# Embedding pooling with the rows split into three bfloat16 pieces

**Profile.** The page is one execution under the profiler, slowest core; times in us unless marked ns, Lnnn a source line. Parts: engine busy times, 40 slices in busy tenths (PEclk is TensorE's granted clock), DMA queues, the critical chain, the costliest instruction groups (busy, mean ns, idle before and its releaser), DMA issues.

```text
span 839.1 us, 16151 instructions
## 1 busy us (share of the span) xinstructions
PE 699.0 (83%) x4040; PEld 616.5 (73%) x4041; DVE 503.3 (60%) x1845; ACT 341.9 (41%) x1204; POOL 410.5 (49%) x432
## 2 busy tenths in 40 slices
PE   0588778888898989898989898967987888878978
PEld 0587767878787878787878787845876767767766
DVE  7756745656556565656565555776665565656530
ACT  0011111111112121211121122179998999989991
POOL 6777777777777777777777777600000000000000
PEclk9995655555558575757576767696999999999999
DMA  5111111111111111111111111000000000000000
GB/s 146 27 27 25 25 27 27 25 27 26 27 26 28 26 26 27 25 25 27 27 27 25 25 27 26 18 27 1 1 1 0 0 0 0 0 0 0 2 1 0
DMA packets 15917, 17.24 MB, mean 21 GB/s; under 512 B 7888, under 2 KB 9056, under 8 KB 15725
## 3 DMA queue, kind: packets, MB, share of 16 engines
q0 software_dynamic: 13312, 13.66, 8.6%
q1 hardware_dynamic: 2580, 3.27, 1.4%
HBM read 16.88 MB, written 0.01 MB: 20 GB/s over the span
## 4 chain that ended last, share of the span: by engine, by line
PE 37%; ACT 26%; POOL 15%; issue 13%; DVE 4%; DVEq 2%; DMA 2%; POOLq 0%; ACTq 0%
PE ps L691 22%; ACT z L228 17%; POOL loop L331 14%; ACT z L219 5%; PE ps L646 3%; PE ps L657 3%; PE ps L661 3%; PE ps L673 2%; DVEq L185 2%; ACT loop L564 2%; DMA loop<-tables,idx_slot 1%; DVE loop L449 1%; PE ps L620 1%; PE ps L618 1%; PE ps L263 1%
## 5 line engine op out<-in xcount | busy, mean ns | idle before, releaser
L331 POOL DMA_INDIRECT loop<-tables,idx_slot x416 | 404.8, 973 | 129.1 <-issue 122.6
L691 PEld LDWEIGHTS ps<-loop 128*128 128x128 f32 x1612 | 305.3, 285 | 62.3 <-issue 54.8
L691 PE MATMUL ps<-loop 128*128 (+1 forms) x1612 | 323.6, 376 | 27.4 <-DVE loop L449 15.3
L449 DVE TENSOR_SCALAR loop<-iota_l,bag_base,seg 128x128 f32<-128x128 bf16 x806 | 233.1, 377 | 110.1 <-issue 56.8
L228 ACT COPY z<-ps 32x40 f32<-32x40 f32 (+1 forms) x768 | 172.7, 225 | 9.8
L263 PE MATMUL ps<-moving,still 128*128 128x208 f32 x512 | 112.3, 368 | 21.3 <-ACT z L228 16.1
L263 PEld LDWEIGHTS ps<-moving,still 128*128 128x128 f32 x512 | 98.6, 206 | 33.6 <-ACT z L228 19.3
L646 PE MATMUL ps<-z,wt 128*128 128x256 f32 x384 | 89.5, 385 | 2.4 <-issue 2.4
L424 DVE TENSOR_SCALAR ge_lo<-iota_l,lo_slot 128x128 bf16<-128x128 bf16 x432 | 87.2, 301 | 4.6 <-DVE lo_slot L419 4.6
L646 PEld LDWEIGHTS ps<-z,wt 128*128 128x128 f32 x384 | 74.0, 194 | 11.9 <-issue 2.9
L519 ACT COPY featT<-ps 128x1024 f32 (+1 forms) x27 | 27.3, 1012 | 133.4 <-PE ps L673 133.4
(11 more groups left out here) (73 smaller groups left out, 393.1 us busy)
## 6 DMA issues: line engine op xcount, KB each, us to landing
loop<-tables,idx_slot POOLq DMA_INDIRECT x416, 2.4
wt<-Wt SPq DMA_DIRECT2D x1, 1536.0 KB
z<-Wb SPq DMA_DIRECT2D x1, 512.0 KB
loop<-Wt SPq DMA_DIRECT2D x1, 512.0 KB, 3.7
featT<-idx SPq DMA_DIRECT2D x1, 208.0 KB, 2.6
featT<-off SPq DMA_DIRECT2D x1, 208.0 KB
out<-loop SPq DMA_DIRECT2D x8, 1.0 KB
x_sb<-xT SPq DMA_DIRECT2D x1, 104.0 KB
```

The lines of the kernel that those rows point to most:

```text
L331: g.indirect_dma_start(rows[:, par, k * D:(k + 1) * D], None, table_rows, bass.IndirectOffsetOnAxis(ap=idx_slot[:, par, k:k + 1], axis=0), ...
L449: last = v.tensor_scalar(member[:, s % 16, :], iota_l[:, :], bag_base[:, bass.ds(ks[s] * -1 + s, 1)], seg[:, par, bass.ds(ks[s], 1)], ALU. ...
L691: mm(ps[:, bass.ds(ks[s] * -D + (s * D + acc * BANK), D)], member[:, s % 16, :], rows[:, par, bass.ds(ks[s] * D, D)], start=False, stop=(s ...
```

**Starting point.**

| what | value |
|---|---|
| timed runs | 840.75, 841.37, 843.89 us (median 841.37) |
| span of the profiled execution | 839.1 us |
| busy in the span | PE 699.0, PEld 616.5, DVE 503.3, POOL 410.5, ACT 341.9 us |
| gathers (L331) | 416, first issued at 5.3 us, last at 535.7 us |
| 40 to 200 us | PE 131.91 of 160 us busy, DVE 98.24, POOL 121.76; granted PE clock 0.60 |
| 400 to 520 us | PE 111.06 of 120 us busy, DVE 71.17, POOL 91.51; granted PE clock 0.68 |
| 560 to 839 us | PE 228.74 of 279 us busy, ACT 245.78, DVE 153.49; granted PE clock 0.93 |

**Computes.**

```python
def _emb_bag_sum(table, idx, off):
    seg = jnp.searchsorted(off, jnp.arange(idx.shape[0]), side='right') - 1
    return jax.ops.segment_sum(table[idx], seg, num_segments=off.shape[0])
...
x = relu(relu(relu(dense_x @ W_bot0 + b_bot0) @ W_bot1 + b_bot1) @ W_bot2 + b_bot2)
pooled = jax.vmap(_emb_bag_sum)(emb_tables, sparse_idx, sparse_off)   # 26 tables of 12500 x 64
T = jnp.concatenate([x[:, None, :], jnp.transpose(pooled, (1, 0, 2))], axis=1)
Z = jnp.einsum('bik,bjk->bij', T, T)
z = jnp.concatenate([x, Z[:, li, lj]], axis=1)                        # pairs i < j
y = relu(relu(z @ W_top0 + b_top0) @ W_top1 + b_top1) @ W_top2 + b_top2
return sigmoid(y[:, 0])
```

**Patch.** Each gathered row is written as the sum of three bfloat16 numbers. The first piece is the upper half of each float32 word, read in place at a stride of two. DVE subtracts it from the row (float32 out), the upper half of that rest is the second piece, and a second subtraction gives the third, stored as bfloat16. This is done for each half of a row buffer, 128 x 512 elements at a time: two subtractions in beat 0 and two after beat 3, so four per table. PE waits for DVE's split and no longer for the gathers themselves; each step becomes three bfloat16 matmuls into the same sum, with a membership matrix in bfloat16. The table loop's half index is passed along; the rest is renamed or moved in memory.

```diff
-        loop = sb("loop", [P, 2 * NR + 16 * P + NR])
+        loop = sb("loop", [P, 4 * NR + NR + 8 * P + NR])
...
-        rows, member, pooled = parts(loop, 2 * NR, 16 * P, NR)
+        rows, rest, third, member, pooled = parts(loop, 2 * NR, 2 * NR, NR, 8 * P, NR)
+        third = third.bitcast(BF16).rearrange("p (a r) -> p a r", a=2)
+        member = member.bitcast(BF16).rearrange("p (s b) -> p s b", b=P)
+
+        def upper(tile):
+            return tile.bitcast(BF16).rearrange("p (a r w) -> p a r w", a=2, w=2)[:, :, :, 1]
+
+        first, second = upper(rows), upper(rest)
...
+            def split(par, it, t, h):
+                half = slice(h * NR // 2, (h + 1) * NR // 2)
+                dve.wait_ge(rows_in[par][h], 128 * it + 128)
+                dve.sem_inc(dve_held, 1)
+                v.tensor_tensor(rest[:, par, half], rows[:, par, half], first[:, par, half],
+                                ALU.subtract).then_inc(rest_made, 1)
+                dve.wait_ge(rest_made, 2 * t + h + 1)
+                dve.sem_inc(dve_held, 1)
+                v.tensor_tensor(third[:, par, half], rest[:, par, half], second[:, par, half],
+                                ALU.subtract).then_inc(split_ready, 1)
...
                     dve.wait_ge(member_used, seen)
                     dve.sem_inc(dve_held, 1)
+                    if u == 0:
+                        split(par, it, t, 0)
...
                     if u == 3:
                         last.then_inc(hot_ready, 1)
+                        split(par, it, t, 1)
...
-                pe.wait_ge(rows_in[par][0], 128 * it + 128)
+                pe.wait_ge(split_ready, 2 * t + 1)
                 for u in range(BEATS):
                     if u == 2:
                         turn(1 - par, t)
-                        pe.wait_ge(rows_in[par][1], 128 * it + 128)
+                        pe.wait_ge(split_ready, 2 * t + 2)
                     pe.wait_ge(member_ready, t * BEATS + u + 1)
                     for s in beat_steps(u):
-                        mm(ps[:, bass.ds(ks[s] * -D + (s * D + acc * BANK), D)], member[:, s % 16, :],
-                           rows[:, par, bass.ds(ks[s] * D, D)], start=False, stop=(s == STEPS - 1),
-                           skip_group_check=True).then_inc(member_used, 1)
+                        bags = ps[:, bass.ds(ks[s] * -D + (s * D + acc * BANK), D)]
+                        for piece in (first, second, third):
+                            last = mm(bags, member[:, s % 16, :], piece[:, par, bass.ds(ks[s] * D, D)], start=False,
+                                      stop=(s == STEPS - 1 and piece is third), skip_group_check=True)
+                        last.then_inc(member_used, 1)
```

More of the change, by code:

```diff
@@ L103, in parts @@
             return found
-        rows, member, pooled = parts(loop, 2 * NR, 16 * P, NR)
+        rows, rest, third, member, pooled = parts(loop, 2 * NR, 2 * NR, NR, 8 * P, NR)
[4 more added lines that the diff above has]
+        first, second = upper(rows), upper(rest)
         rows = rows.rearrange("p (a r) -> p a r", a=2)
-        member = member.rearrange("p (s b) -> p s b", b=P)
+        rest = rest.rearrange("p (a r) -> p a r", a=2)
         top0, top1, wt1, y_out = parts(loop, Y0 // P * CH, Y1 // P * CH, Y0 // P * Y1, 2 * CH)
@@ L158, in build @@
         rows_in = [[sem(f"rows_in_{par}{h}") for h in "ab"] for par in ("even_", "odd_")]
+        rest_made = sem("rest_made")
+        split_ready = sem("split_ready")
         member_ready = sem("member_ready")
@@ L434, in _, with table_sums @@
             find_seg(0, 0)
-            def table_sums(par, t):
+            def split(par, it, t, h):
[8 more added lines that the diff above has]
+                                ALU.subtract).then_inc(split_ready, 1)
+            def table_sums(par, it, t):
                 ks = stair_registers(mybir.EngineType.DVE, t)
@@ L462, in _ @@
                 for par in range(2):
-                    table_sums(par, 2 * it + par)
+                    table_sums(par, it, 2 * it + par)
             def stage(at, slot, first=0, end=FEA):
@@ L675, in turn, with table @@
                 last.then_inc(turned, 1)
-            def table(par, it, t, tiles={}, tile=None):
+            def table(par, t, tiles={}, tile=None):
                 ks = stair_registers(mybir.EngineType.PE, t)
@@ L703, in _ @@
                 for par in range(2):
-                    table(par, it, 2 * it + par)
+                    table(par, 2 * it + par)
             for half in range(2):
-                it0 = MLP_FROM + NCH // 2 * half
+                t0 = 2 * MLP_FROM + NCH * half
                 with pe.Fori(0, NCH // 2 - half) as c:
                     for par in range(2):
-                        table(par, c + it0, 2 * c + (2 * it0 + par), MLP_TILES[par], lambda i: mlp_tile(c, half, i))
+                        table(par, 2 * c + (t0 + par), MLP_TILES[par], lambda i: mlp_tile(c, half, i))
             for par in range(2):
-                table(par, T // 2 - 1, T - 2 + par, LAST_TILES[par], lambda i: mlp_tile(NCH // 2 - 1, 1, i))
+                table(par, T - 2 + par, LAST_TILES[par], lambda i: mlp_tile(NCH // 2 - 1, 1, i))
             mlp_tile(NCH // 2 - 1, 1, 5)
```

**Estimate beforehand.** The prediction took POOL's gathers to bound the table stage and summed 841 us before, plus 28 for delayed gathers, minus 4 for shorter matmuls, minus 2 after the last gather, to 863 us, 80% between 842 and 884.

**After the run.** Slower: a run takes 12.2% more time than it did.

The changed kernel took 944.35 us (median of 4 runs, 943.69 to 945.49) against 841.06 us before (4 runs, 839.93 to 843.89): 1.122 times as long, 95% interval 1.118 to 1.126.

A forecast was written before the change was run, and what follows sets the result against it.

The forecast's parts named there:

- POOL sets the pace, so the rest matters little: Table stage: 416 gathers on POOL, 1.25 us each, 520 us in all, run almost without a gap and set the pace.
- POOL's mere 6.5 us of waiting: Table stage: POOL waits only 6.5 us for ACT's freed buffers, the most that shorter matmuls can return there.
- priced as a delay to POOL: DVE subtractions: 2.6 us a table, each microsecond delaying gathers 0.35 to 0.5 us, so 0.9 to 1.3 us a table.
- Three bfloat16 passes shorten the matmuls: Pooling matmuls, busy 323.6 us: three bfloat16 passes should shorten them, returning 4 us of at most 6.5 inside the table stage.
- After the last gather 2 us gained: Some 23 steps of the last table after the last gather: less matmul and one more split, put at 2 us gained.
- Subtractions hold up gathers, 24 to 34 us: Table stage: four two-operand subtractions a table on DVE stretch the gathers they meet, 24 to 34 us over 26 tables.
- 28 us more, 4 less and 2 less: Terms of the sum: gather delay adds 28 us, shorter matmuls in the table stage return 4, the end after the last gather 2.

**Why the prediction was wrong.**

The direction was forecast and the size was not: 863 us, at most 884, against a measured 944.35 us. The step that failed is that POOL's gathers set the pace and the subtractions cost only what they take from the gathers: the sum had no term for the time that they add to a loop between DVE and PE. The main cause of the 103 us is that the four subtractions of a table were put in series into that loop, which was nearly as long as POOL's pace already. DVE reads the counts of a table from PE, makes the membership matrices, PE sums with them and counts the offsets of the next table, and so on; this loop closes once per table. With the subtractions where the change put them, a table took 23.92 us instead of 20.07, and 25 cycles of 3.85 us are 96 us. With every subtraction and matmul kept, but both pairs issued earlier in DVE's order, the kernel took 864.60 us: 80 of the 103 us came from the place of the subtractions.

- **POOL sets the pace, so the rest matters little: wrong after the change.** The forecast took POOL's mere 6.5 us of waiting as a sign that a slower DVE or PE would not show. It shows only that the others kept up with 20.0 us a table, not by how much. PE's waits for gathered rows show how much: 10.5 us in all, 0.4 us a table. The split asked for two pairs of 1.5 us of DVE's time in line with the loop, and in the changed kernel POOL waited 84.4 us for freed row buffers.
- **The split was priced as a delay to POOL and never as a latency in DVE's order: the missing term.** Two moves test it: the second pair alone issued two beats earlier gave back 57 us (886.9 us), the first pair alone issued before the wait for the counts gave back 45 us (899.1 us).
- **Three bfloat16 passes shorten the matmuls: wrong.** The pooling matmuls were busy for 323.6 us before and 328.2 us after. A float32 step took 0.24 us at 2.4 GHz and 0.46 us at 1.2 GHz, and a step in three pieces takes 0.51 to 0.52 us at either level. It is paced by dispatch: nearly four register updates a step where there were about two. With the row addresses fixed, so that one update is left (and wrong rows are summed), four steps took 0.82 us instead of 2.05 us at 1.2 GHz, and the kernel 847.5 us although the split was still there. So shorter steps would have made room in the loop for the split, and they did not come.
- **After the last gather 2 us gained: the other way.** The last pooling matmul started 10.4 us after the last gather in the kernel before and 29.1 us after it in the changed kernel, 18.7 us lost. With the three matmuls and no subtractions it was 23.4 us, while the last gather came as early as before: the 13 us that this kernel lost lie there.
- **The two parts need each other.** The split with float32 steps alone cost 84 us (925.5 us against 841.6), the three matmuls without the split 13 us (854.8 us), together 103 us. The dearer part is the split, as long as the steps of the loop stay long.
- **Subtractions hold up gathers, 24 to 34 us: right in kind, mis-sized, and mostly off the path.** In the changed kernel the mean gather went from 973 to 984 ns, 4.6 us over 416, while POOL was waiting for others anyway. With both pairs moved out of the loop it was 1001 ns against 958 ns without subtractions, 17.9 us of gather time, and the last gather started 12.4 us later. The Trainium skill, page "SBUF — State Buffer", section "SBUF: two separate sides", says that a DVE instruction with two SBUF inputs, against a GpSimd instruction that reads SBUF, takes a port pair that the two share, and that whichever starts first keeps it while the other blocks. The runs agree in part: a gather that started at 363.10 us, while a subtraction ran, took 1.33 us, but one that started at 347.51 us took the usual 0.94 us although a subtraction began at 347.73 us and took its usual 0.69 us.

That the kernel with both pairs moved took 864.60 us, next to the forecast 863, is luck. Its last gather starts 11.6 us later than in the kernel before, and the pooling behind that gather takes 10.2 us longer, where the forecast had 28 us more, 4 less and 2 less.

The move of the second pair returned 2.2 us a table, more than the pair's own 1.5 us. The traces account for it in two parts: PE's wait for that pair, 34.0 us in 25 times in the changed kernel (1.4 us each), is gone, and the next beat, which took 2.05 us behind the wait, takes 1.18 us (at 382.52 us of that run, both at 1.2 GHz). That the wait had emptied what was dispatched ahead fits this; no run varies it by itself, so it stays open.

**What to carry to other kernels.**

An engine that is nearly never idle sets the pace, but a loop through two other engines can be just as long behind it: before adding work to an in-order engine, follow the loop once round and add the new instructions in series, wherever they stand ahead of what the next engine waits for. Then ask whether the work can stand in an idle time of that engine instead; here the same change cost 103 us with its subtractions in one place and 22 us with them in another. And price a matmul that is split into smaller ones with addresses from registers by its dispatch as well as by its passes, and compare it with the old one at the clock at which the old one ran.

**What the hardware showed that was not expected.**

A step with three register-addressed matmuls had a pitch of 0.51 to 0.52 us whether TensorE ran at 1.2 or at 2.4 GHz, while 12 such matmuls dispatched ahead took 0.58 us together.

The record of the granted clock has to be checked against durations. From 40 to 200 us it gives 1.00 for the changed kernel and 0.60 for the kernel before, as if the slower kernel had run at the higher clock. But the eight transposes of each table there take 1.95 us in the changed kernel, what they take at a granted 0.50 (369.43 us), and 1.91 to 1.92 us in the kernel before. By these durations the transposes ran at 1.2 GHz in both. The first transposes of the changed kernel that take 1.07 us start at 298.65 us.
